# Linear graph passes: continuation products in groups of four instead of groups of eight

**Trace summary.** How to read it: one execution, slowest core, us unless ns; L and a number is a source line. 1 busy time by engine, 2 the same in 40 slices (tenths; PEclk the granted TensorE clock), 3 DMA queues, 4 the chain that set the end, 5 groups by cost and what they waited for, 6 DMA issues and landing times.

```text
span 6816.8 us, 154026 instructions
## 1 busy us (share of the span) xinstructions
PE 5081.3 (75%) x41931; PEld 4357.1 (64%) x41932; DVE 4404.3 (65%) x12639; ACT 2281.9 (33%) x4114; POOL 3621.2 (53%) x3315
## 2 busy tenths in 40 slices
PE   2111556678878777399978888888888869998997
PEld 1111545567777677377767777777777757776776
DVE  5886888878888788733366666666666663334334
ACT  1000877754544444200044444444444430001000
POOL 3887888867777777000047777777777730000000
PEclk7555776755555555699979989899999969998998
DMA  3224767655454555288734444444444427885886
GB/s 69 58 62 68 258 239 259 250 164 140 137 138 134 140 139 133 87 268 267 237 89 117 117 117 117 117 117 117 117 117 117 117 68 247 267 268 174 268 267 206
DMA packets 768495, 1089.08 MB, mean 160 GB/s; under 512 B 347733, under 2 KB 489717, under 8 KB 768327
## 3 DMA queue, kind: packets, MB, share of 16 engines
q1 hardware_dynamic: 637196, 842.53, 38.9%
q0 software_dynamic: 131232, 245.82, 16.1%
HBM read 847.73 MB, written 240.15 MB: 160 GB/s over the span
## 4 chain that ended last, share of the span: by engine, by line
POOL 46%; PE 27%; issue 14%; DVE 10%; SPq 1%; DMA 1%; ACT 1%; DVEq 0%; POOLq 0%; ACTq 0%
POOL gath L639 23%; POOL kept_rows L629 23%; PE ps L840 14%; PE ps L856 10%; DVE qp L1343 2%; DVE qp L1344 2%; PE ps L668 2%; PE ps L741 1%; PE ps L657 1%; POOL tab L618 0%; SPq L389 0%; DVE tab L1639 0%; DVE tmp L1137 0%; DVE node L1141 0%; DVE node L1134 0%
## 5 line engine op out<-in xcount | busy, mean ns | idle before, releaser
L629 POOL DMA_INDIRECT kept_rows<-table,src_s x1616 | 2000.5, 1238 | 541.3 <-issue 513.2
L639 POOL DMA_INDIRECT gath<-table,src_s x1616 | 1549.9, 959 | 551.9 <-issue 492.1
L715 PE MATMUL ps<-msg,onehot_f 128*128 128x101 f32 (+1 forms) x6464 | 1295.0, 364 | 42.1 <-DVE msg L1523 20.7
L715 PEld LDWEIGHTS ps<-msg,onehot_f 128*128 128x128 f32 x6464 | 1152.6, 268 | 112.6 <-DVE msg L1523 95.3
L840 PE MATMUL ps<-qp,tab 128*128 128x288 bf16 x6120 | 849.1, 287 | 141.4 <-DVEq L1066 141.3
L1608 DVE TENSOR_REDUCE msg<-ps 128x96 f32<-128x288 f32 x873 | 399.5, 458 | 814.4 <-PE ps L856 735.8
L947 ACT ACTIVATE onehot_f<-onehot 128x512 f32<-128x512 bf16 x808 | 888.2, 1100 | 0.0
L1095 DVE TENSOR_TENSOR acc<-acc,ps 128x101 f32 (+1 forms) x3232 | 826.9, 256 | 39.4
L840 PEld LDWEIGHTS ps<-qp,tab 128*128 128x128 bf16 x6120 | 599.9, 98 | 294.7 <-issue 142.1
L951 ACT ACTIVATE msg<-logit 128x16 f32<-128x16 f32 (+1 forms) x808 | 179.7, 222 | 1810.1 <-DVE logit L1721 1130.0
L689 PE MATMUL ps<-ident_bf,onehot 128*128 128x128 bf16 x3232 | 401.1, 263 | 508.3 <-DVE onehot L1074 486.2
(11 more groups left out here) (269 smaller groups left out, 6612.1 us busy)
## 6 DMA issues: line engine op xcount, KB each, us to landing
tab<-alist SPq DMA_DIRECT2D x612, 320.0 KB, 3.2
tab<-alist SPq DMA_DIRECT2D x576, 256.0 KB, 3.6
alist<-tmp SPq DMA_DIRECT2D x280, 512.0 KB, 3.7
fetch<-kept_rows SPq DMA_DIRECT2D x202, 400.0 KB
gath<-fetch SPq DMA_DIRECT2D x404, 200.0 KB
eattr<-in_edge_attr SPq DMA_DIRECT2D x1616, 48.0 KB
onehot_f<-alist SPq DMA_DIRECT2D x153, 288.0 KB, 3.2
onehot_f<-alist SPq DMA_DIRECT2D x144, 256.0 KB, 3.7
```

The costliest lines, as they stand in the source:

```text
L629: pool.indirect_dma_start(kept_rows[:, n % 2, t, :], None, table[0], bass.IndirectOffsetOnAxis(ap=src_s[:, s:s + 1], axis=0)).then_inc(gat ...
L639: pool.indirect_dma_start(gath[:, q * GROUP + j, 0:2 * D], None, table[1], bass.IndirectOffsetOnAxis(ap=src_s[:, s:s + 1], axis=0)).then_i ...
L715: m = mm(ps[:, 6 + q % 2, t * PITCH:t * PITCH + width], onehot_f[:, q, t, :], source(t), start=True, stop=True)
```

**Starting point.**

| What | Value |
|---|---|
| Time, median of 3 | 6827.54 us (6823.32 to 6831.7) |
| Profiled execution, its own time | 6818.57 us |
| Span of the profile | 6816.8 us |
| TensorE busy (matmul) | 5081.3 us, 75% |
| VectorE busy | 4404.3 us, 65% |
| GpSimd busy | 3621.2 us, 53% |
| Mean DMA rate | 160 GB/s |
| Chain that ended last, by engine | POOL 46%, PE 27%, issue 14%, DVE 10% |

**Task.**

```python
def _L1_gnn_ref(feat, weight, bias, src, dst):
    ...
    msg = feat[src] * ci[src, None]
    agg = jax.ops.segment_sum(msg, dst, num_segments=N) * cj[:, None]
    h = jnp.where(in_deg[:, None] > 0, agg, feat)
    return jnp.matmul(h, weight) + bias

def _gcn_conv(x, row, col, W, b, n):          # called twice by layer 3
    ...
    h = x @ W
    msg = h[r] * norm[:, None]
    out = jax.ops.segment_sum(msg, c, num_segments=n)
    return out + b

edge_index = jnp.stack([src, dst])
x = _layernorm(x + _L0_gnn_ref(x, edge_index, ...), axis=-1)
x = _layernorm(x + _L1_gnn_ref(x, L1_gnn_weight, L1_gnn_bias, src, dst), axis=-1)
x = _layernorm(x + _L2_gnn_ref(x, edge_index, edge_attr_96, ...), axis=-1)
x = _layernorm(x + _L3_gnn_ref(x, edge_index, ...), axis=-1)
```

**Change tried.** The group is four matrices instead of eight, with two groups to a unit and so ten to a list. Each group keeps a bank (banks 2 to 6 in turn, each used twice in a list) and an addition. Fewer places are padded: 428 groups of 4 at most against 239 of 8, so that MORE_LISTS falls from 48 to 44 and the continuation matrices of a pass from 1920 to 1760. The additions of a list with continuations go from 6 to 11, those of a pass from 291 to 491, and VectorE reads 12 list offsets into registers for each such list, in two loads, where it read 8 in one. The build stage has 68 bodies of four chunks instead of 70. Four gathered units instead of two are stored before the build, and 44 instead of 46 during it. Some constant tables share memory, to make room.

```diff
-LG = 8
+LG = 4
 UNITS = 5
+UNIT_GROUPS = 2
+UNIT_MORE = UNIT_GROUPS * LG
+LIST_GROUPS = UNITS * UNIT_GROUPS
...
-MORE_LISTS = -(-MORE_GROUPS // UNITS)
-MORE = MORE_LISTS * UNITS * LG
+MORE_LISTS = -(-MORE_GROUPS // (2 * LIST_GROUPS)) * 2
+MORE = MORE_LISTS * UNITS * UNIT_MORE
...
-KEPT_SORT, KEPT_KEYS, KEPT_LISTS = 28, 4, 2
+KEPT_SORT, KEPT_KEYS, KEPT_LISTS = 28, 4, 4
...
+        def group_bank(u, n):
+            g = u * UNIT_GROUPS + n
+            return 2 + g % UNITS, g // UNITS
...
 # SyncE, before a unit is loaded
-                        sp.wait_ge(bank_full[2 + u], sp.snap(w + (BUILT + number * MORE_LISTS)))
+                        j, nth = group_bank(u, UNIT_GROUPS - 1)
+                        sp.wait_ge(bank_full[j], sp.snap(w * GROUP_USES + (BUILT + number * GROUP_USES * MORE_LISTS + nth + 1 - GROUP_USES)))
                         load_unit(u, w, True)
...
 # TensorE
-                            at = load_list_at(mybir.EngineType.PE, half * UNITS + u, row)
-                            pe.wait_ge(bank_free[2 + u], pe.snap(k * 2 + (BUILT + number * MORE_LISTS + half)))
-                            for t in range(LG):
-                                m = mm(ps[:, 2 + u, 0:3 * D].rearrange("p (n c) -> p n c", n=3), stream[u][:, UNIT_PAIRS + t, :],
-                                       qp[:, :, bass.ds(at[t], D)], start=(t == 0), stop=(t == LG - 1))
-                            m.then_inc(bank_full[2 + u], 1)
+                            at = load_list_at(mybir.EngineType.PE, half * UNITS + u, row, UNIT_MORE)
+                            for n in range(UNIT_GROUPS):
+                                j, nth = group_bank(u, n)
+                                pe.wait_ge(bank_free[j], pe.snap(k * (2 * GROUP_USES) + (BUILT + (number * MORE_LISTS + half) * GROUP_USES + nth)))
+                                for t in range(LG):
+                                    m = mm(ps[:, j, 0:3 * D].rearrange("p (n c) -> p n c", n=3), stream[u][:, UNIT_PAIRS + n * LG + t, :],
+                                           qp[:, :, bass.ds(at[n * LG + t], D)], start=(t == 0), stop=(t == LG - 1))
+                                m.then_inc(bank_full[j], 1)
...
 # VectorE
-                per_list = UNITS + 1
+                per_list = LIST_GROUPS + 1
+                pairs_at = (UNITS - 1) * UNIT_GROUPS
                 with dve.Fori(0, MORE_LISTS // 2, 1) as k:
                     for half in range(2):
-                        ws = load_ws(dve.snap(k * 2 + half))
+                        first = dve.snap((k * 2 + half) * W_ROW + W_AT)
+                        ws = load_list_at(mybir.EngineType.DVE, 0, first, 8) + load_list_at(mybir.EngineType.DVE, 0, first + 8, W_ROW - 8)
                         for n in range(per_list):
-                            u = n if n < UNITS - 1 else UNITS - 1
-                            j = half if n == UNITS - 1 else 2 + u
-                            uses = k + (BUILT + number * BANK_PASS[half] + 1) if j < 2 else k * 2 + (BUILT + number * MORE_LISTS + half + 1)
-                            add_bank(j, n % 2, dve.snap(uses), dve.snap(k * (2 * per_list) + (adds + half * per_list + n)),
-                                     ws[0 if j < 2 else 1 + u])
+                            if n == pairs_at:
+                                j, uses, w = half, k + (BUILT + number * BANK_PASS[half] + 1), ws[0]
+                            else:
+                                g = n - (n > pairs_at)
+                                j, nth = group_bank(g // UNIT_GROUPS, g % UNIT_GROUPS)
+                                uses, w = k * (2 * GROUP_USES) + (BUILT + (number * MORE_LISTS + half) * GROUP_USES + nth + 1), ws[1 + g]
+                            add_bank(j, (half * per_list + n) % 2, dve.snap(uses), dve.snap(k * (2 * per_list) + (adds + half * per_list + n)), w)
```

More of the change, by code:

```diff
@@ L43 @@
 RING = 4
-LG = 8
+LG = 4
 UNITS = 5
+UNIT_GROUPS = 2
+UNIT_MORE = UNIT_GROUPS * LG
+LIST_GROUPS = UNITS * UNIT_GROUPS
 UNIT_PAIRS = -(-NB // UNITS)
-UNIT = UNIT_PAIRS + LG
+UNIT = UNIT_PAIRS + UNIT_MORE
 W_LISTS = NW - 1
@@ L58 @@
 BANK_PASS = [(W_LISTS + 1) // 2, W_LISTS // 2]
-ADDS_PASS = W_LISTS + MORE_LISTS * UNITS
-W_AT = MORE_LISTS // 2 * LG
-W_ROW = 8
+ADDS_PASS = W_LISTS + MORE_LISTS * LIST_GROUPS
+GROUP_USES = LIST_GROUPS // UNITS
+W_AT = MORE_LISTS // 2 * UNIT_MORE
+W_ROW = 12
+LISTS_READ = 16 * (10 + LIST_GROUPS)
 BUILT = LBODIES * RING + 1
@@ L111 @@
 LTURNS = [(k, c, min(c + 8, LCOLS)) for k in range(2) for c in range(0, LCOLS, 8)]
-assert KEPT % 2 == 0 and KEPT_AHEAD % 2 == 0 and KEPT_BUILD % 2 == 0 and 2 * ITERS == KEPT
-assert LISTS[-1][0] * P * P <= EDGES and MORE_LISTS % 2 == 0 and MORE_LISTS < W_LISTS and UNITS < W_ROW and PAIRS < 4095
+assert KEPT % 2 == 0 and KEPT_AHEAD % 2 == 0 and KEPT_BUILD % 2 == 0 and 2 * ITERS == KEPT and KEPT_AHEAD + (ITERS - 1) // 8 * 10 >= 2 * ITERS - 2
+assert LISTS[-1][0] * P * P <= EDGES and MORE_LISTS % 2 == 0 and MORE_LISTS < W_LISTS and LIST_GROUPS < W_ROW and PAIRS < 4095
 assert TILES % 16 == 0 and NSC <= 16 and PROJ_ITERS * PB == NB and TILES * P >= EDGES
@@ L171, in gnn_stack @@
         ident_bf = sb("ident_bf", [P, P], BF16)
-        iota = sb("iota", [P, P], BF16)
-        iota_hi = sb("iota_hi", [P, NB])
         ones = sb("ones", [P, P])
@@ L188, in gnn_stack @@
         iota2 = sb("iota2", [P, 2 * P], BF16)
+        iota = iota2[:, :].rearrange("p (d h) -> p d h", h=2)[:, :, 0]
+        iota_hi = tab[:, NB * D:NB * (D + 1)]
         gath = sb("gath", [P, BODY, 2 * D])
@@ L371, in load_blocks, with load_list_at @@
                 skip_runtime_bounds_check_because="the setup writes at most (NB - 1) * PITCH")[1]
-        def load_list_at(engine, row, at, n=LG):
+        def group_bank(u, n):
+            g = u * UNIT_GROUPS + n
+            return 2 + g % UNITS, g // UNITS
+        def load_list_at(engine, row, at, n):
             return nc.values_load_multi_w_load_instructions(
@@ L449, in _ @@
             sp.wait_ge(s_lists, 144)
[L450 to L454, removed]
+            more = lrow_dram[0, 0:MORE].rearrange("(k g t) -> g k t", g=2 * UNITS, t=UNIT_MORE)
+            sp.dma_start(lrow[:, 0:W_AT].rearrange("g (k t) -> g k t", t=UNIT_MORE), more).then_inc(s_lists, 16)
+            firsts = lrow_dram[1:2, 0:MORE].rearrange("a (w g t) -> a w g t", g=LIST_GROUPS, t=LG)
+            for n in range(LIST_GROUPS):
+                sp.dma_start(wrows[:, 0:MORE_LISTS, 1 + n], firsts[:, :, n, 0], allow_slow_non_contiguous=True).then_inc(s_lists, 16)
             def store_chunk(r, n):
@@ L513, in load_unit @@
                     sp.dma_start(stream[u][:, UNIT_PAIRS:, :].rearrange("p t d -> p (t d)"),
-                                 alist[:, bass.ds(w * (UNITS * LG * P) + (MORE_AT + u * LG) * P, LG * P)]).then_inc(chunk_moved[u], 16)
+                                 alist[:, bass.ds(w * (UNITS * UNIT_MORE * P) + (MORE_AT + u * UNIT_MORE) * P, UNIT_MORE * P)]).then_inc(chunk_moved[u], 16)
             def stream_list(number):
@@ L529, in stream_list @@
                         if w == MORE_LISTS:
-                            sp.wait_ge(bank_full[2 + u], BUILT + (number + 1) * MORE_LISTS)
+                            j, nth = group_bank(u, UNIT_GROUPS - 1)
+                            sp.wait_ge(bank_full[j], BUILT + (number + 1) * GROUP_USES * MORE_LISTS + nth + 1 - GROUP_USES)
                         elif u < UNITS - 1:
@@ L574, in _ @@
             g.memset(eps[:, :], 1e-5).then_inc(s_const, 1)
-            g.iota(iota[:, :], [[1, P]], base=0, channel_multiplier=0, allow_small_or_imprecise_dtypes=True).then_inc(s_const, 1)
-            g.iota(iota_hi[:, :], [[1, NB]], base=0, channel_multiplier=0, allow_small_or_imprecise_dtypes=True).then_inc(s_const, 1)
+            g.iota(iota2[:, :].rearrange("p (d h) -> p d h", h=2), [[1, P], [0, 2]], base=0, channel_multiplier=0,
+                   allow_small_or_imprecise_dtypes=True).then_inc(s_const, 1)
+            g.iota(iota_hi, [[1, NB]], base=0, channel_multiplier=0, allow_small_or_imprecise_dtypes=True).then_inc(s_const, 1)
             g.iota(step_col, [[P, NSC]], base=0, channel_multiplier=1, allow_small_or_imprecise_dtypes=True).then_inc(s_const, 1)
@@ L583, in _ @@
             g.tensor_copy(ident_bf[:, :], ident[:, :]).then_inc(s_const, 1)
-            g.iota(iota2[:, :].rearrange("p (d h) -> p d h", h=2), [[1, P], [0, 2]], base=0, channel_multiplier=0,
-                   allow_small_or_imprecise_dtypes=True).then_inc(s_const, 1)
             pool.wait_ge(s_ready, READY["tiles"])
@@ L847, in list_pass @@
                 with pe.Fori(0, MORE_LISTS // 2, 1) as k:
-                    row = pe.snap(k * LG)
+                    row = pe.snap(k * UNIT_MORE)
                     for half in range(2):
@@ L864, in list_pass @@
                             m.then_inc(chunk_used, 1)
-            pe.wait_ge(s_lists, 240)
+            pe.wait_ge(s_lists, LISTS_READ)
             pe.wait_ge(s_ready, READY["list1"])
@@ L1180, in _ @@
```

(20 more changed lines are left out.)

**After the run.** Faster: a run takes 1.3% less time than it did.

The changed kernel takes 6738.31 us (median of 4, 6731.0 to 6745.14) against 6826.01 us for the kernel before in the same comparison: 87.7 us less, ratio 0.9868 with a 95% interval of 0.9855 to 0.9881. The forecast was 40 us less.

A forecast was written before the change was run, and what follows sets the result against it. TensorE was taken to bound the linear passes, with VectorE the limit after the change, and GpSimd's gathers the stages before. 6827.5 less 30 us (linear passes) and 10 us (build) gave about 6788 us, between 6752 and 6865 us.

The forecast's parts named there:

- first step: Linear passes: TensorE is the limit at 0.122 us a product; 160 fewer products a pass remove 59 us in three passes.
- the step that handed half of it back: Linear passes: eleven banks at 0.98 us plus offset reading make VectorE the limit at 11.23 us a list, leaving 30 us.
- The second guess: Lists with continuations in the linear passes: VectorE's reading of twelve offsets costs 0.45 us visible a list.
- both terms: VectorE's time in a list: 0.98 us a bank, 10.78 us for eleven, and 0.45 us for reading the offsets.
- the case in which the reading hides: Linear passes: offset reading hides entirely, TensorE stays the limit, and the kernel takes 6759 us.
- The 10 us in front of the linear passes: Build stage: 16 gathers leave it, where one comes every 1.98 us against 1.34 us later, saving about 10 us.
- The strongest rival: Linear passes: offset reading costs 1.2 us, a list 11.98 us, the kernel about 6887 us; chance of slower 0.23.

The follow-up runs named there:

- the second comparison: The changed kernel run once more, nothing altered, against the kernel before on the chip of two other runs: 6751.08 us against 6836.02 us, ratio 0.9873.

**Why the prediction had the direction and missed the size.**

**The main cause of the gain is that TensorE makes 160 products fewer in each of three linear passes, at an unchanged pace of 819 products in 100 us.** With the 160 products put back, as padding, in groups of four and with all eleven additions, the kernel took 6824.5 us against 6829.4 us for the kernel before; without them, and with the build still at its old length, it took 6771.7 us against 6836.0 us. Taken against the kernel before, that is 5 and 64 us less, so the products carry about 59 us; the traces give 57 to 61 us for the three passes. TensorE does not wait for the matrices in these passes: it is busy all of 100 us, and SyncE waits half of the time for it before it loads more. The forecast had this as its first step, and it held: 0.122 us a product, 59 us.

**What failed is the step that handed half of it back.** The prediction said that one bank costs VectorE 0.98 us where two stand back to back, that eleven then take 10.78 us of the 10.90 us of a list, and that with the reading of the offsets VectorE becomes the limit at 11.23 us, which leaves 30 of the 59 us. But the two reduces 0.98 us apart were not set by VectorE. The second waited for a group of eight products, and eight times 0.122 us is 0.98 us. TensorE's timeline of the kernel before shows that group ending at 5851.48 us, 0.04 us ahead of the reduce at 5851.52 us:

```profile
5850.34 1.14 PE L856 MATMUL ps<-qp,onehot_f 128*128 x8
...
5852.55 1.14 PE L856 MATMUL ps<-qp,tab 128*128 x8
```

The next reduce, at 5853.73 us, begins the same 0.04 us behind its own group (5852.55 + 1.14 = 5853.69), and in front of that one, after 1.27 us of idle time, the profile does name TensorE.

With nothing to wait for, a bank costs VectorE 0.84 us (four reduces in a row of the changed kernel began at 5800.67, 5801.52, 5802.36 and 5803.20 us), and eleven cost 9.3 us. The profile names no releaser in front of the reduce at 5851.52 us, where only 0.04 us of idle time is left; that blank was taken for a pace.

**The second guess erred the other way.** Reading the twelve offsets was put at 0.45 us a list and takes about 1.0 us (a second reading of all twelve lengthened the gap from 1.09 and 1.46 us to 2.08 and 2.46 us). With the loop's own turn the gap is 1.3 us on average. 9.3 + 1.3 is 10.6 us, under TensorE's 10.90 us, so VectorE stays hidden, with about 0.3 us to spare. That there is little room is shown by the same run: one more reading, 1.0 us a list, made VectorE the limit, the three linear passes 95 us longer (0.7 us for each of their 132 lists with continuations) and the kernel 6839.6 us. With both terms right the sum would have been the 6759 us that the prediction gave for the case in which the reading hides; the 6738 us measured lie below even that, for which see the next paragraph. With 0.98 us a bank and the gap's true 1.3 us a list would have come to about 12.1 us and the kernel, by the prediction's own sum, to about 6900 us, slower than before. So the right direction is owed in part to two errors that pulled opposite ways.

**The 10 us in front of the linear passes were too few, and for another reason.** The prediction counted 16 gathers that leave the build, where each is slower. With these gathers out of the build, but with the 160 products and all 70 build bodies kept, the kernel was only 4.9 us faster than the one before (6824.5 against 6829.4 us, not clear of noise). With only the two bodies put back into the change, eight chunks in all, it lost 20.6 us (6771.7 against 6751.1 us). So it is the two bodies that count. About 10 of these 20.6 us are a wait in that run's trace: SyncE stores the last chunks of the build ahead of the gathered rows, and GpSimd waited 23.9 us there instead of 13.5 us. The kernel before waited only 9.2 us at that point, since it stored two units more during its build, so this wait explains part of the loss in that run and not what the change gained. It may also be why the moved gathers alone showed so little, as the wait grew with them; no run separates the two. Where the rest of the 20.6 us arises stays open. Single traces can't tell: in the trace of the kernel before, the first linear pass begins at 2852.6 us, and in that of the same kernel with its buffers moved in SBUF, at 2880.7 us.

**The strongest rival was the right question with the wrong price.** As the way to a slower kernel the prediction named a list of 11.98 us, if the reading costs 1.2 us. The reading with its loop costs 1.3 us, and the list takes 10.90 us, because the rival too stood on 0.98 us a bank and not on 0.84.

**What the change does not do:** the smaller groups gain nothing by themselves. The kernel before with 44 lists, still in groups of eight with six additions a list, took 6749.5 us beside 6751.1 us for the change. Groups of four allow 44 lists for any edges (428 groups at most, 10 to a list), and their 200 more additions a pass are hidden: with the products put back, which makes it 240 more additions a pass, the three passes were only 2.6 us longer than before. Nor does the move of the buffers by 288 bytes matter: done alone it left the time at 6827.8 us against 6829.4 us. Of the 85 us measured in the second comparison, 59 us go with the products and 21 us with the two build bodies; the other 5 us, for all else that was changed, are not clear of noise.

**What to carry to other kernels.**

Before a distance between two instructions of one engine is taken as its own pace, look at what the engine that feeds it did in that moment: if the distance is a whole multiple of the feeder's step (here 8 products of 0.122 us) and the feeder ends just ahead of the second instruction (here 0.04 us), it is likely the feeder's. A stretch in which everything already stands ready shows the engine's own pace. When an engine with spare time takes on more work, count everything it does in a period, register reads and loop turns too, and double the item with no price in a run of its own: that shows both the price and how much room is left. And where a change shortens a list, look also for the stage that builds the list: its end can hold up another engine by queue order alone. Lastly, compare a run that puts one part back with the kernel before too, in its waits and not only in its time; else a wait that the run itself brought in is counted as the change's gain.

**What the runs showed of the hardware.**

Reading list offsets from SBUF into VectorE's registers takes about 1.0 us for twelve, 83 ns each, and the engine is idle meanwhile: 1.09 and 1.46 us of "issue" before a list's first reduce, 2.08 and 2.46 us with the reading doubled. The Trainium skill (Runtime: NRT & Kernel Launch, "Instruction fetch mechanics") gives about 200 ns a register for the runtime's own register loads, which that page takes to come from HBM; no run here prices those, and from SBUF the measured price is less than half of it.

A projection of seven equal steps right behind a linear pass ran at a granted clock of 0.50, though TensorE had been busy all the time at 1.00 in that pass until it waited for the projection's first inputs (3.80 us directly before its first transposes). In one trace of the change the clock returned to 1.00 at the fourth step, in another not within the projection: together with the first step of the next one, 8.3 us between two runs of one kernel.
